# Filling two early waits of TensorE with unread products of the unit matrix in a four-part sequence kernel

## The chip, the cores and the metric
The kernel runs on one core of a Trainium2 chip. The metric is the device time of one execution in microseconds, lower is better; the time before is the median of three runs. The engines are TensorE (PE, with its weight loads as PEld), VectorE (DVE), ScalarE (ACT), GpSimd (POOL) and SyncE (SP), which issues most DMA transfers.

## What is computed
The input x has 4 sequences of 512 tokens and 256 features. Four parts follow each other, each added to x after a layer norm:

```python
x = x + _L0_attn_ref(_layernorm(x), w_project, w_out)        # causal, 16 heads of 16
x = x + _L0_ffn_ref(_layernorm(x), router_w, ..., expert_b)  # 8 experts, top 2 for each output feature
x = x + _L1_attn_ref(_layernorm(x), w_qkv, w_proj)           # 16 heads of 128, 4 key/value heads
x = x + _L1_ffn_ref(_layernorm(x), gate_W, ..., down_scales) # gated MLP 256 -> 2048 -> 256, 4-bit weights
```

Only the start of the first part is touched:

```python
qkv = jnp.einsum('bsd,od->bso', x, w_project)
att = jnp.einsum('bhqd,bhkd->bhqk', q, k) / math.sqrt(HEAD_DIM)
att = jnp.where(causal[None, None, :, :], jnp.float32(-1000000000.0), att)
att = jax.nn.softmax(att, axis=-1)
```

## The kernel before
`build` makes a unit matrix in f32 and in bf16 (`ident`, `identb`, lines 2353 to 2360) and then runs four parts, the first of them `layer0_attention`. A matrix product at more than bf16 precision is done as three bf16 products of high and low parts (`three`, lines 603 to 613), so the normalised rows, the projection weights, the queries and the keys are each split into a `_hi` (ScalarE) and a `_lo` (VectorE) tile.

Work that needs a PSUM bank for a short time is a list of pairs (kind, argument), and the banks 0, 1 and 7 (`MAXB`) are handed round in the list's order. PE, ScalarE and VectorE all walk through the same list (`work` and two functions `take`). For the first sequence the list is `START` (lines 247 to 249): two turned halves of the rows (`xT`), the queries and keys of four blocks of 128 features (`qk`, in the order 0, 2, 1, 3), then ten units of row maxima for head group 0 (`max`), two for group 1, the turned maxima of group 0 (`turn`), and eight more units for group 1. `PREPARE` is the first six of these pieces.

Before the loop over `START`, PE waits for the mask of GpSimd (`const`, line 601). `xT` waits for the four normalised blocks (line 616), `qk` for the parts of the turned rows (lines 608 and 609) and, before piece 2, for both parts of the projection weights (lines 750 to 752). Before the piece `len(PREPARE)` PE waits for constant rows, and in `max_scores` for the stacks of its head group (line 636). A unit of maxima multiplies stacked queries and keys, adds the mask as a product of `identb` and `maskneg` (line 648), and VectorE reduces the bank to maxima (line 928).

A stack holds the high and low parts of the queries (`qs`) or the keys (`ks`) of all heads in the rows that one product needs. It is made by DMA: SyncE stores the four tiles of queries and keys of blocks 0 and 2 to `scratch_q` and `scratch_k` (lines 470 to 477), each as soon as ScalarE or VectorE has made it, and reads them back (lines 478 to 483, and `stack_part`, lines 407 to 413). All of this is in the one queue of SyncE, in program order, and ahead of it stand the loads of x, of the projection weights and of the output weights, the zeros of the stacks (line 466) and their constant rows (line 468). Behind it come the stacks of group 1, the stores and stacks of the other two blocks (`copy_parts`, lines 484 to 487), and the maxima of group 0 (`shift_group`, line 488), which the first scores of `score_unit` wait for (line 718). The next weights (lines 493 to 498) are issued after that. The scores go to the banks 2 to 5; `STB` names 2 and 4, where the pairs begin.

Of the kernel before, what the change touches and what calls it, by code (L numbers as in the profile page):

```python
# [25 lines left out]
P = 128  # L26
# [216 lines left out]
def max_work(g):  # L243
    return [("max", (g, n)) for n in range(10)]
# [3 lines left out]
PREPARE = [("xT", 0), ("xT", 1)] + [("qk", m) for m in QK_ORDER]  # L248
# [3 lines left out]
def bank_work(first, last):  # L252

    def behind_turn(g, work):
        return work[:1] + [("turn", g)] + work[1:]
    def with_den(g, work, at):

        return work[:at] + [("den", (g - 1) % NG)] + work[at:]
    m, back, proj = max_work(2), [("back", 0), ("back", 1)], [("proj", 0), ("proj", 1)]
    if last:  # L260
        work = m[:5] + back[:1] + m[5:6] + back[1:] + m[6:8] + proj[:1] + m[8:9] + proj[1:] + m[9:]
    else:
        b, p = ([], []) if first else (back, proj)
        work = (m[:2] + PREPARE[:2] + m[2:3] + PREPARE[2:4] + m[3:4] + b[:1] + PREPARE[4:] + m[4:5] + b[1:] + m[5:7]
                + p[:1] + m[7:8] + p[1:] + m[8:])
    w = [
        [("v", 0), ("v", 1), ("turn", 1)] + work + ([("rT", 0), ("rT", 1)] if last else []),
        behind_turn(2, max_work(3)),
        behind_turn(3, max_work(0)),
        behind_turn(0, max_work(1)),  # L270
    ]
    w = [with_den(g, x, 3 if g == 0 else 2) if g or not first else x for g, x in enumerate(w)]
    return w[:2] + LAST_GROUPS if last else w
# [8 lines left out]
def ring(work):  # L282

    return [x for part in work for x in (part if isinstance(part, list) else [part]) if x[0] != "rt"]
# [16 lines left out]
def layer0_attention(nc, glob, A):  # L301
    X, ps, ident, identb = glob["X"], glob["ps"], glob["ident"], glob["identb"]
    passed_dve, passed_pool, passed_sp = glob["passed"]
    scratch_q, scratch_k = glob["scratch_q"], glob["scratch_k"]
    with ExitStack() as stack:
# [65 lines left out]

        MAXB, STB, PVB = (0, 1, 7), (2, 4), 6
        NB0 = len(MAXB)
        BATCH_WORK = sum(map(len, bank_work(False, False)))
        TOP0 = 14
        LATE = [("den", NG - 1), ("back", 0), ("back", 1), ("proj", 0), ("proj", 1)]

        def bank(n, width=BANK, off=0):
            return ps[:, n * BANK + off:n * BANK + off + width]
# [9 lines left out]
        def schedule(b, first, last):  # L389

            n = len(START) if first else len(START) - len(LATE) + BATCH_WORK * b
            turn = len(START) % NB0 if first else (len(START) - len(LATE)) % NB0
            for g, work in enumerate(bank_work(first, last)):
                yield g, in_group(work), n, turn
                n, turn = n + len(ring(work)), (turn + len(ring(work))) % NB0


        LAST_WORK = len(START) - len(LATE) + BATCH_WORK * (B - 1) + sum(len(ring(w)) for w in bank_work(False, True))
        assert BATCH_WORK % NB0 == 0, "a batch's work starts in the same bank"

# [19 lines left out]
        with nc.Block() as block:  # L420
# [179 lines left out]
            def _(pe):  # L600
# [73 lines left out]
                def first_router(n, u, parity):  # L674
# [5 lines left out]
                    pe.wait_ge(s_b3, 96 * (B if u == NU - 1 else B - 1))  # L680
                    pe.wait_ge(s_taken, n + 1 - NB0)
                    cols = slice(BANK * u, BANK * (u + 1))
# [10 lines left out]
                def work(b, n, parity, kind, arg, ahead, t_next=0):  # L693


                    reach(pe, s_taken, n + 1 - NB0)

# [45 lines left out]
                def queries_back(t, out):  # L743
# [2 lines left out]
                        mm = pe.transpose(out(P, P * q), o_raw[:, P * q:P * (q + 1)], ident[:, :])  # L746
                    return mm

                for n, (kind, arg) in enumerate(START):
                    if n == KC:  # L750
                        pe.wait_ge(wsplit_hi, 1)
                        pe.wait_ge(wsplit_lo, 1)
                    if n == len(PREPARE):
                        pe.wait_ge(s_ones, 16 * 10)
                    work(0, n, n % NB0, kind, arg, 0)

# [1676 lines left out]
```

## Time and profile before

| | us |
|---|---|
| median of 3 runs | 1122.26 (1119.94 to 1122.33) |
| profiled execution | 1122.76 |
| its span, from the first to the last instruction | 1121.0 |
| PE busy | 979.8 (87%) |
| DVE busy | 838.5 (75%) |
| ACT busy | 505.4 (45%) |
| POOL busy | 285.7 (25%) |

The profile is of one execution, whose time is 0.5 us above the median; 1.76 us lie outside its span. Busy times are sums over the instructions of an engine. PEclk is the clock granted to TensorE as a share of 2.4 GHz, so that 0.50 is 1.2 GHz; over the whole span its mean is 0.947. The record of that clock begins with its first entry and reads 1.00 in all that lies before it. Starts are in us from the beginning of the span.

### The profile page before, as it was taken

To read this page: it belongs to the slowest core of one execution; us is meant where nothing else is said; L and a number is where in the kernel's file an instruction comes from. 1 tells how busy PE (TensorE), PEld (TensorE's weight loads), DVE (VectorE), ACT (ScalarE), POOL (GpSimd) and SP (SyncE) were. 2 spreads that over 40 slices of the span, in tenths; PEclk is the share of its full clock that TensorE was granted. 3 is DMA by queue.
4 is the path that set the end of the run, shared out by engine and by line. 5 is a ranking of instruction groups with operands and counts; after the bars stand their busy time and mean duration, and the time that the engine had idled before them with its cause. 6 is when DMAs were issued, how large, how long until landed. Compare 5 with 4: busy or idle time off the path is not lost. (4 is left out here: it accounts for less than half of the span.)

```text
span 1121.0 us, 19913 instructions
## 1 busy us (share of the span) xinstructions
PE 979.8 (87%) x6885; PEld 578.7 (52%) x6960; DVE 838.5 (75%) x1560; ACT 505.4 (45%) x996; POOL 285.7 (25%) x324
## 2 busy tenths in 40 slices
PE   3798989797989788798696999899978999999997
PEld 1444545454546354364243584665755555655554
DVE  4777777663899989899997876857654777777765
ACT  2154545354675665664553515234222444444443
POOL 3343434441513131313350402213154200000000
PEclk9799999998989889798798999999979999999999
DMA  7522121200101001010000100001011000000000
GB/s 201 101 80 93 62 92 57 76 2 1 48 1 47 1 1 47 0 47 0 1 1 20 34 7 20 21 11 30 11 45 39 4 1 20 1 19 0 20 1 19
DMA packets 37087, 35.87 MB, mean 32 GB/s; under 512 B 8584, under 2 KB 33416, under 8 KB 37008
## 3 DMA queue, kind: packets, MB, share of 16 engines
q1 hardware_dynamic: 36048, 34.05, 10.5%
q10 hardware_dynamic: 960, 0.79, 0.5%
q8 instruction: 47, 0.77, 0.3%
q14 instruction: 32, 0.26, 0.1%
HBM read 27.28 MB, written 6.29 MB: 30 GB/s over the span
## 5 line engine op out<-in xcount | busy, mean ns | idle before, releaser
L928 DVE TENSOR_REDUCE bm<-ps 128x4 f32<-128x512 f32 x160 | 102.1, 684 | 31.2 <-PE ps L648 29.6
L827 ACT ACTIVATE pt<-ps 128x1024 f32<-128x1024 f32 (+1 forms) x96 | 82.0, 881 | 71.0 <-PE ps L724 70.6
L2216 ACT ACTIVATE g<-ps 128x512 f32<-128x512 f32 x64 | 38.2, 596 | 134.4 <-PE ps L2163 107.6
L2266 DVE SCALAR_TENSOR_TENSOR g<-g,ps 128x512 f32<-128x512 f32 x64 | 43.9, 686 | 54.7 <-ACT g L2216 54.4
L644 PE MATMUL ps<-ks,qs 96*128 96x512 bf16 (+3 forms) x256 | 67.9, 321 | 9.7 <-DMA ks<-scratch_k 5.4
L1720 PE MATMUL ps<-wp_hi,oT_hi 128*128 128x256 bf16 x256 | 71.2, 278 | 5.4 <-DVE oT_lo L1951 5.4
L591 POOL TENSOR_SCALAR_AFFINE_SELECT pt<-pt 128x256 f32<-128x256 f32 (+1 forms) x96 | 48.0, 506 | 108.9 <-ACT pt L827 108.4
L2179 PE MATMUL ps<-ew_hi,it_hi 128*128 128x256 bf16 x256 | 69.9, 273 | 6.0 <-DVE it_lo L2282 6.0
L179 POOL TENSOR_TENSOR mag_w<-stage 128x512 f32<-128x512 fp8e4 x24 | 26.4, 1100 | 180.9 <-DVE stage L166 180.9
L1720 PE MATMUL ps<-wp_lo,oT_hi 128*128 128x256 bf16 x256 | 71.2, 278 | 0.0
L1720 PE MATMUL ps<-wp_hi,oT_lo 128*128 128x256 bf16 x256 | 71.1, 278 | 0.0
L1351 ACT ACTIVATE far<-far 128x256 f32<-128x256 f32 x128 | 51.5, 407 | 41.8 <-DVE far L1472 41.8
L2179 PE MATMUL ps<-ew_hi,it_lo 128*128 128x256 bf16 x256 | 69.8, 273 | 0.0
L2179 PE MATMUL ps<-ew_lo,it_hi 128*128 128x256 bf16 x256 | 69.8, 273 | 0.0
L1486 DVE SCALAR_TENSOR_TENSOR X<-ps,cw,X 128x256 f32<-128x256 f32 (+1 forms) x128 | 61.9, 483 | 9.5 <-DVE X L1486 4.9
L204 PE MATMUL ps<-rw_hi,xr_hi 128*128 128x512 f32 x128 | 64.8, 507 | 2.0 <-ACTq L1360 1.5
L1155 POOL TENSOR_TENSOR wt<-lg,tourney 128x2048 f32<-128x2048 f32 x8 | 36.6, 4576 | 100.1 <-DVE tourney L1460 100.1
L1155 POOL TENSOR_TENSOR wt<-first_lg,tourney 128x2048 f32<-128x2048 f32 x7 | 31.9, 4550 | 98.9 <-DVE tourney L1460 98.9
L738 PE MATMUL ps<-pt,v 128*32 128x128 f32 (+3 forms) x512 | 49.2, 457 | 8.5 <-POOL pt L591 8.5
L724 PE MATMUL ps<-qs,ks 98*128 98x512 bf16 (+3 forms) x256 | 52.2, 307 | 3.2 <-DMA qs<-mt_lo 3.2
L1236 PE MATMUL ps<-first_lg,ties 128*128 128x256 bf16 x120 | 23.6, 333 | 33.1 <-ACT first_lg L1328 32.7
L206 PE MATMUL ps<-rw_hi,xr_lo 128*128 128x512 f32 x128 | 52.0, 406 | 0.0
(309 smaller groups left out, 2762.6 us busy)
## 6 DMA issues: line engine op xcount, KB each, us to landing
qs<-scratch_q SPq DMA_DIRECT2D x64, 64.0 KB, 2.6
ks<-scratch_k SPq DMA_DIRECT2D x52, 64.0 KB, 2.6
q_next<-in_w_qkv SPq DMA_DIRECT2D x4, 768.0 KB, 4.5
X<-in_x SPq DMA_DIRECT2D x4, 512.0 KB, 7.0
w_next<-in_router_w SPq DMA_DIRECT2D x4, 512.0 KB, 3.8
w_next<-in_expert_w SPq DMA_DIRECT2D x4, 512.0 KB, 4.6
p_next<-in_w_proj SPq DMA_DIRECT2D x4, 512.0 KB, 5.6
out<-X SPq DMA_DIRECT2D x8, 256.0 KB, 2.3
```

The source lines that it names most:

```text
L204: pe.matmul(out, x_hi(c), w_hi[:, c, cols], start=False, stop=False)
L206: mm = pe.matmul(out, x_lo(c), w_hi[:, c, cols], start=False, stop=(c == KC - 1))
L644: pe.matmul(ps[:, o + P * i:o + P * (i + w)], qs[0:SHIFT, h, P * j:P * (j + 1)], ks[0:SHIFT, h, P * k0:P * (k0 + w)], start=(i == 0), stop ...
L724: mm = pe.matmul(ps[:, c:c + w], ks[:, h, P * kt:P * (kt + 1)], qs[:, h, P * kt:], start=True, stop=True, skip_group_check=True)
L738: mm = pe.matmul(ps[HB * h:HB * (h + 1), PVB * BANK + P * kt:(PVB + 1) * BANK], v[:, kt, HG * g + h, :], pt[kt][:, h, :], start=(kt == 0), ...
L827: act.activation(pt[kt][:, heads[0]:heads[-1] + 1, :], src, ACT.Exp).then_inc(s_exp, 1)
L928: ins = dve.tensor_reduce(bm[:, 2 * g + i // 5, 4 * (i % 5):4 * (i % 5) + 4], src.rearrange("p (k q) -> p k q", k=4), AX_X, ALU.max)
L1155: pool.tensor_tensor(wt[:, :, :], lg[t % 2][:, :, :], over_experts(mid), ALU.subtract).then_inc(s_mid, 1)
L1351: act.activation(far[:, e, :], far[:, e, :], ACT.Copy, accum_out=cw[t % 2][:, e:e + 1]).then_inc(s_cw, 1)
L1486: dve.scalar_tensor_tensor(x, bank(4 + u, D, D * e), c_t[:, 2 * u + e:2 * u + e + 1], x, ALU.mult, ALU.add).then_inc(s_c, 1)
L1720: mm = pe.matmul(out, lhs[a](c), rhs[b_](c), start=(n == 0), stop=(n == 3 * chunks - 1), **kw)
L2179: mm = pe.matmul(bank(6 + t // 2, D, D * (t % 2)), a[m % 2][:, P * t:P * (t + 1)], w[2][:, m % 2, D * (m // 2):D * (m // 2 + 1)], start=(m ...
```

## The change
A function `keep_clocked(count)` issues products of `identb` with itself, 128 by 128 by 128 in bf16, into the first 128 columns of bank 4 (`STB[1]`). Each begins and ends its own accumulation, and nobody reads the result; the scores overwrite it later. It is called once before the loop over `START`, with 90 products, which PE issues after its wait for `const` and before its wait for the first normalised rows; and once with 80 products before piece `len(PREPARE)`, ahead of the waits for the constant rows and for the stacks of group 0. The products wait for nothing themselves. No other engine's program is changed.

```diff
+        FIRST_ROWS, FIRST_STACKS = 90, 80
...
+                def keep_clocked(count):
+
+                    for _ in range(count):
+                        pe.matmul(bank(STB[1], P), identb[:, :], identb[:, :], start=True, stop=True, skip_group_check=True)
+
+                keep_clocked(FIRST_ROWS)
                 for n, (kind, arg) in enumerate(START):
+                    if n == len(PREPARE):
+                        keep_clocked(FIRST_STACKS)
                     if n == KC:
                         pe.wait_ge(wsplit_hi, 1)
                         pe.wait_ge(wsplit_lo, 1)
```

## Rows read from the trace of the kernel before

**Rows 1.** The page: the chain that ended last, shares of the span by line.
```profile
PE ps L2163 13%; PE ps L2179 7%; POOL mag_w L179 0%; DVE it_lo L2282 0%; DVE xT_lo L2261 0%; POOL ew_hi L182 0%; POOL ew_lo L184 0%; ACT xT_hi L2209 0%; PE ps L2149 0%; DVE g L2266 0%; ACT g L2216 0%; POOL stage L175 0%; DVE stage L163 0%; DVE stage L166 0%; DVE stage L160 0%
```

**Rows 2.** Timeline to 14.6 us: start, duration, engine, line, operation, count, [idle before, releaser].
```profile
2.72 0.29 POOL L528 TENSOR_SCALAR_AFFINE_SELECT maskneg<-maskneg 128x128 bf16<-128x128 bf16 x1
...
11.03 1.75 DVE L1018 TENSOR_TENSOR first_lg<-first_lg 128x1536 bf16<-128x1536 f32 x1
...
11.25 1.94 PE L618 MATMUL ps<-ident,xn 128*128 128x128 f32 x8 [11.25 <-DVE xn L868]
...
13.90 0.58 PE L611 MATMUL ps<-xT_hi,first_lg 128*128 128x512 bf16 x1 [0.71 <-ACT xT_hi L786]
```

**Rows 3.** Timeline of PE, queries and keys: a pair early, a pair late.
```profile
15.56 0.64 PE L611 MATMUL ps<-xT_lo,first_lg 128*128 128x512 bf16 x1
15.99 1.06 PE L611 MATMUL ps<-xT_hi,first_lg 128*128 128x512 bf16 x2
...
19.30 0.38 PE L611 MATMUL ps<-xT_lo,first_lg 128*128 128x512 bf16 x1
19.52 0.60 PE L611 MATMUL ps<-xT_hi,first_lg 128*128 128x512 bf16 x2
```

**Rows 4.** Windows: length, busy PE, PEld, DVE, ACT, POOL, PEclk, DMA share, GB/s.
```profile
14.00:19.00 5.00, 5.00 (x13) 1.68 (x13) 1.24 (x2) 0.60 (x1) 4.91 (x9) 1.00 0.91 186
21.90:25.90 4.00, 0.00 (x0) 0.00 (x0) 0.70 (x2) 0.58 (x1) 0.00 (x0) 1.00 0.47 135
27.20:32.80 5.60, 5.53 (x30) 3.57 (x31) 4.80 (x8) 0.00 (x0) 0.00 (x0) 0.50 0.81 144
33.00:36.20 3.20, 2.10 (x16) 0.88 (x13) 3.13 (x11) 0.00 (x0) 0.00 (x0) 1.00 1.10 172
36.40:39.60 3.20, 3.20 (x18) 1.67 (x19) 3.20 (x6) 0.00 (x0) 0.00 (x0) 0.50 1.16 139
43.10:46.40 3.30, 3.19 (x14) 1.98 (x15) 0.00 (x0) 1.02 (x1) 2.70 (x5) 0.50 0.15 57
```

**Rows 5.** SP's issues by time; landings of ones_row; KB and us to landing of two.
```profile
13.40 1.23 SPq L468 DMA_DIRECT2D ks<-ones_row  x2
17.28 0.35 SPq L476 DMA_DIRECT2D scratch_q<-qk_hi  x1
20.57 0.32 SPq L476 DMA_DIRECT2D scratch_k<-qk_lo  x1
21.02 1.76 SPq L412 DMA_DIRECT2D qs<-scratch_q  x4
...
DMA to landing us min/median/max: 5.8/5.8/5.9
...
scratch_q<-qk_hi SPq DMA_DIRECT2D x1, 128.0 KB, 2.7
qs<-zeros SPq DMA_DIRECT2D x4, 128.0 KB, 7.9
```

**Rows 6.** Timeline: the first product of the maxima and VectorE's ten reductions behind it.
```profile
27.27 0.59 PE L644 MATMUL ps<-ks,qs 96*128 96x512 bf16 x1 [5.43 <-DMA ks<-scratch_k]
28.00 6.13 DVE L928 TENSOR_REDUCE bm<-ps 128x4 f32<-128x512 f32 x10 [4.80 <-PE ps L648]
```

**Rows 7.** Timeline: the first scores, and VectorE behind the value projection.
```profile
43.21 1.01 PE L724 MATMUL ps<-qs,ks 98*128 98x512 bf16 x2 [3.20 <-DMA qs<-mt_lo]
46.75 0.69 DVE L885 COPY v<-ps 128x512 f32<-128x512 f32 x1 [3.67 <-PE ps L611]
```

**Rows 8.** Timeline of PE: products of 128 columns at either clock.
```profile
28.71 0.31 PE L644 MATMUL ps<-ks,qs 96*128 96x128 bf16 x1
28.82 0.32 PE L648 MATMUL ps<-maskneg,identb 128*128 128x128 bf16 x1
...
61.95 0.40 PE L724 MATMUL ps<-qs,ks 98*128 98x128 bf16 x4
62.19 0.27 PE L644 MATMUL ps<-ks,qs 96*128 96x256 bf16 x1
```

## The prediction

> **What bounds the kernel now.** I read the page first. TensorE (PE) has the most busy time, and the chain that ended last runs through the matmuls of the last stage, so it says nothing of the first microseconds [rows 1]. The change sits there, so I followed the first 50 us in order of time instead, looking at each step for what ended the wait before it. The first transposes start at 11.25 us, when VectorE (DVE) has normalised the rows; the 24 matmuls for queries and keys start at 13.90 [rows 2]. They are 0.43 us apart until 19.3 and 0.22 us apart after that [rows 3]: 512 columns at 1.2 GHz and at 2.4 GHz. The record of the granted clock names no level below 1.00 in 14 to 19 us [rows 4], so there the spacing is what I believe. By that record the clock was up until 25.9 and half in 27.2 to 32.8 [rows 4]. The two waits of PE that the change fills are 0 to 11.25 and some 5.4 us until 27.27, where the first product of layer 0's row maxima waits for the stacks [rows 6].
>
> What stands between 19 and 27.27 is the queue of SyncE (SP). It stores four tiles to scratch, the first at 17.28 and the fourth at 20.57, and then issues their eight reads as stacks from 21.02 on, in order, 1.8 us for each four [rows 5]. PE starts 27.27 - 21.02 = 6.25 us after the first read is issued. From 28.00 on DVE is the bound: ten reductions in 6.13 us without a gap between them (0.61 us apart), and it is busy for 3.13 of 3.20 us and for all of 3.20 in the two windows after that [rows 4, 6]. The wait of PE before 43.21 is for the turned maxima of group 0, which SP issues behind the stacks of groups 2 and 3, in the same queue [rows 7]. I see nothing after 20 us that depends on a fixed time: the first loads have gone, and the next weights are issued behind the chain. So what the chain gains by 28 us is carried to the end about one for one.
>
> **The change, part by part.** It adds 170 matmuls of 128 columns with their weight loads, and moves nothing.
>
> Block 1, 90 products. PE is released when the mask is made, at 2.72 + 0.29 = 3.01 us [rows 2]. At the low clock a 128-column bf16 product follows the one before it after 0.107 us (28.71, 28.82); at the high clock four of them start within 0.24 us (61.95 to 62.19), so 0.06 us each [rows 8]. The rows show the clock rise 5.3 us after dense work began (13.90 to 19.2), 5.6 (27.2 to 32.8) and 3.3 (43.1 to 46.5, where the copy of the values then begins) [rows 3, 4]. From 3.05 that is 6.4 to 8.7 us, when 31 to 53 products are done; the other 59 to 37 take 3.5 to 2.2 us. The block ends at 9.9 to 10.9, before the rows at 11.25: no delay.
>
> What a high clock would save. The transposes would be shorter, but the low parts also wait for w_lo (11.03 + 1.75 = 12.78) [rows 2], so the first qk product comes 0.2 us earlier, at 13.7. Twelve products lead to the key half that SP needs: 0.43 x 12 = 5.1 us at the low clock, 0.22 x 12 = 2.6 at the high one with a wait of 0.05 for the second low part. They end at 16.35 instead of 19.0: 2.65 us earlier.
>
> What is late next. I do not carry these 2.65 us over, because SP's stores would meet a full queue. The zeros and constant rows are issued up to 14.6; the constant rows landed 5.8 and 5.9 us after issue, at 19.2 and 19.9, and the first store, issued at 17.28, took 2.7 us to 20.0, right behind them [rows 5]. The DMA engines are 0.91 busy in 14 to 19 us [rows 4]. Issued at 15.9, the first store would stand behind the same transfers, so I take it to land at 20.0 still. The first read is then issued at 20.0 instead of 21.02: a gain of 1.0 us, with 2.65 as the other end if the stores don't queue. This also makes the result tolerant. SP has issued the fourth store (20.57 + 0.32) 1.9 us after the twelfth product ended, so any end up to 18.1 gives the whole 1.0.
>
> Block 2, 80 products. The 24 products end by 19.0 (21.7 before). At 0.06 us the block takes 4.8 us, to 23.8; the stacks come at 26.25. No delay, and 2.5 us of idle left, in which the clock may fall or not: in 21.9 to 25.9 PE was idle and the clock was still up, and low from 26.0 [rows 4]. If it is up at 26.25, the first unit (one product of 512 columns and a mask) is ready some 0.28 us sooner, from 0.73 us between 27.27 and 28.00 to 0.45. All further units are DVE's: at the low clock its reductions already had no gaps, so their cover is complete and they are worth nothing. I take half, 0.15.
>
> A last term is bounded from both sides. The projection of the values runs at the low clock from 43.2 to 46.4 at least, and DVE waits 3.67 us for it [rows 4, 7]. With the pause before it kept, the clock there may return sooner or later than in this execution: up to 1.6 us less (half of 3.3) or 1.1 more (half of 5.6 - 3.3). I take 0, as nothing in the change decides it.
>
> Extra instructions to load: pairs of weight load and product follow each other 0.06 us apart where they are short [rows 8], so PE is not starved there, and here it has slack; bounds 0 to 0.3 (the slack of block 1 is 0.35), taken 0. Sum: 1.0 + 0.15 = 1.15 us. The profiled execution took 1122.76 us, with a span of 1121.0 and 1.76 around it, 0.5 over the median of 1122.26. From the median: 1121.1.
>
> A rule that speaks against the change: the eight transposes at 11.25 are all that PE does between block 1 and 13.7. In 33.0 to 36.2 PE was busy for 2.10 of 3.20 us and the clock fell all the same [rows 4]. The Trainium skill, "TensorE: Matmul & The Clock Gate", Part 4 (PE-mode transpose), says that transposes don't count as busy the way matmuls do. By that rule the gap would run from 10.9 to 13.7, and the clock could be lost before the work it is meant for; what that gives is the second rival.
>
> **The rivals.**
> *The stores don't queue.* The first lands 2.7 us or less after issue although the zeros are under way, and all of 2.65 + 0.28 = 2.9 us is gained: 1119.3. For it: transfers are spread over 16 engines, and some may be free sooner. Against it: landings of 5.8 and 7.9 us for all that was issued between 6 and 14.6 [rows 5].
> *The clock falls again before 13.7.* The rows show a fall some 4.2 us after dense work ended (21.8 to 26.0) and one out of sparse work [rows 4]; 4.2 us from 9.9 to 10.9 is 14.1 to 15.1, and sooner if the transposes are no more than an interruption, so this may well happen. If it returns 3.3 us after 13.7, at 17.0, the twelfth product ends at 17.9 and the 1.0 us stands. If it returns 5.6 us after, at 19.3, it ends at 18.8, and 0.2 to 0.3 is left: 1122.0. The forecast holds in between. The Trainium skill, same page, Part 1, says that the number of matmuls at the low clock differs from run to run of one kernel; by that the executions would spread between these.
> *Slower: the products of the unit matrix don't raise the clock.* Then block 1 takes 90 x 0.107 = 9.6 us, to 12.7, and delays the transposes by 1.45; block 2 follows 24 products that end near 23.1 and takes 4.8 to 8.6 us, to 27.9 to 31.7, against stacks at 28.7. It decides from 28.7 on: 1.45 if the clock is up by then (1123.7), 4.4 if not (1126.7), middle 1125.2. Against it: the clock rose at 39.6 out of a stretch in which the mask's product with the same unit matrix was a part of every unit [rows 4, 8].
>
> **How the numbers follow.** About 0.2% (2.2 us) can be told from no change. Forecast, 1121.1: 0.60. No queueing, 1119.3: 0.17. Clock lost and late, 1122.0: 0.15. Overrun, 1123.7 to 1126.7: 0.08. The last term (-1.6 to +1.1) goes with each, and can carry a case over either bound. The range runs from 1119.1 (near the first rival) to 1123.5 (forecast plus 1.1 and the 1.3 by which the runs differ), leaving out most of the overrun. Faster by over 0.2%: most of the first rival and a little of the forecast, 0.20; slower: 0.09; within: 0.71.
>
> **What would show it.** Right: unit products start near 3.05 and end before 11.25; the 512-column spacing at 14 to 16 us is 0.22; the first scratch store, issued near 15.9, takes some 4 us to land; the first stack read is issued near 20.0; the first product of the maxima near 26.25; DVE's reductions still 0.61 apart. Wrong: a first read before 19.5 (no queueing), a spacing of 0.43 beyond 18 us (clock lost), the maxima starting as soon as block 2 ends (overrun), or a PE start well after 3.05 (instructions late). The largest risk is the landing of the first store, of which one execution is all I have.

## The result, and the profile after

The changed kernel took 1118.59 us (median of 6 runs, 1116.62 to 1639.85), the kernel before 1121.1 on the same chip (6 runs). The run of 1639.85 us was disturbed, with a mean granted clock of 0.55, and the ratio is taken without it: 0.9971, 95% interval 0.9957 to 0.9985. That is 3.2 us less (2.5 by the two medians), where 1.15 were forecast. The time is 0.5 us below the range.

In the first 28 us of the profiled execution the two blocks and the first reduction came near the forecast. The clock was not up for the first queries and keys, and the first store was issued at 17.33 us instead of 15.9. Timeline of the changed kernel, with the columns of [rows 2]; the rows answer [rows 2, 5, 6]. A line number above 374 is one higher than before, above 750 nine higher.

```profile
3.07 7.21 PE L753 MATMUL ps<-identb 128*128 128x128 bf16 x90 [3.07 <-POOL maskneg L529]
...
6.69 1.41 DVE L863 BATCH_NORM_STATS2 stats<-X 128x6 f32<-128x256 f32 x4 [0.93 <-DMA X<-in_x]
...
11.62 1.09 PE L619 MATMUL ps<-ident,xn 128*128 128x128 f32 x8 [1.34 <-DVE xn L877]
...
17.32 0.72 PE L612 MATMUL ps<-xT_hi,first_lg 128*128 128x512 bf16 x2
...
17.33 0.36 SPq L477 DMA_DIRECT2D scratch_q<-qk_hi  x1
...
19.86 0.32 SPq L477 DMA_DIRECT2D scratch_k<-qk_lo  x1
...
20.32 0.81 SPq L413 DMA_DIRECT2D qs<-scratch_q  x2
...
20.90 4.63 PE L753 MATMUL ps<-identb 128*128 128x128 bf16 x80
26.55 0.38 PE L645 MATMUL ps<-ks,qs 96*128 96x512 bf16 x1 [1.02 <-DMA ks<-scratch_k]
...
27.02 3.08 DVE L937 TENSOR_REDUCE bm<-ps 128x4 f32<-128x512 f32 x5 [4.60 <-PE ps L649]
```

Both blocks are done before what they wait for. The first stack read is issued at 20.32 instead of 21.02, and VectorE's first reduction starts 0.98 us earlier than at 28.00 [rows 6]. Windows of the same kernel, columns as in [rows 4]:

```profile
3.00:10.30 7.30, 7.21 (x90) 7.04 (x90) 4.11 (x12) 1.97 (x2) 1.28 (x3) 1.00 0.94 308
10.80:14.10 3.30, 1.09 (x8) 0.95 (x10) 3.15 (x6) 1.08 (x2) 0.65 (x3) 1.00 1.13 311
14.30:17.50 3.20, 3.17 (x8) 1.13 (x8) 0.54 (x2) 0.60 (x1) 3.14 (x2) 0.50 1.04 202
17.70:25.50 7.80, 7.80 (x96) 5.88 (x94) 2.40 (x4) 1.79 (x3) 1.72 (x7) 1.00 0.53 159
26.50:31.10 4.60, 3.81 (x28) 1.91 (x28) 4.08 (x7) 0.00 (x0) 0.00 (x0) 1.00 0.88 170
41.60:48.20 6.60, 5.81 (x26) 3.76 (x27) 1.13 (x6) 1.02 (x1) 5.14 (x10) 0.50 0.29 110
```

The clock rose inside block 1 (the 90 products took 7.21 us, where 0.107 us each would be 9.6), was lost again for 14.3 to 17.5, and came back for the rest of the queries and keys. It was up for the first maxima, and low throughout 41.6 to 48.2. In the kernel before it had returned at 46.5. VectorE's two copies of the values show what this did:

```profile
45.99 0.69 DVE L894 COPY v<-ps 128x512 f32<-128x512 f32 x1 [3.95 <-PE ps L612]
48.51 0.69 DVE L894 COPY v<-ps 128x512 f32<-128x512 f32 x1 [1.82 <-PE ps L612]
```

Before, they started at 46.75 [rows 7] and 48.06. So the lead of 0.98 us is a lag of 0.45 at 48.5 us: in this execution nothing of the start's gain is left. Yet its span is 1117.2 us against 1121.0. Most of the difference arises later, at places that the change doesn't touch: the instruction of VectorE that starts at 206.07 us in the kernel before starts at 207.97 in the changed one, that of 224.68 at 224.69, that of 273.17 at 271.88 and that of 1100.15 at 1096.33.

One of them is the last sequence of the attention stage. SyncE's issues there, first before, then after:

```profile
206.96 3.20 SPq L412 DMA_DIRECT2D ks<-scratch_k  x4
210.44 3.86 SPq L515 DMA_DIRECT2D stage<-b_part  x6
214.51 0.42 SPq L494 DMA_DIRECT2D w_next<-in_router_w  x1
```

```profile
208.85 1.82 SPq L413 DMA_DIRECT2D ks<-scratch_k  x4
210.95 3.86 SPq L516 DMA_DIRECT2D stage<-b_part  x6
215.02 0.42 SPq L495 DMA_DIRECT2D w_next<-in_router_w  x1
```

And TensorE's wait for the masked scores, which GpSimd makes behind a cast of those next weights; again before, then after:

```profile
221.21 1.93 PE L738 MATMUL ps<-pt,v 128*32 128x512 f32 x8 [3.50 <-POOL pt L591]
```

```profile
221.76 1.39 PE L739 MATMUL ps<-pt,v 128*32 128x512 f32 x8 [2.15 <-POOL pt L592]
```

The cast itself, before, then after:

```profile
219.76 1.04 POOL L543 CAST rw_hi<-w_next 128x1024 fp32r<-128x1024 f32 x1 [7.73 <-DMA w_next<-in_expert_w]
```

```profile
220.31 1.04 POOL L544 CAST rw_hi<-w_next 128x1024 fp32r<-128x1024 f32 x1 [6.38 <-DMA w_next<-in_expert_w]
```

The four issues of `ks` took 1.38 us longer before (3.20 against 1.82), and the wait was 1.35 us longer (3.50 against 2.15). The cast starts 12.80 us after the first of these issues before, and 11.46 after. What fell onto them shows in the DMA queues between 206 and 209.5 us in the kernel before (packets, MB, share):

```profile
q8 instruction: 1, 0.02, 2.2%
q14 instruction: 1, 0.01, 1.3%
```

Queue 8 is taken to bring TensorE's program: the kernel before has 47 of its packets and the changed one 49, of 16 KB each (0.77 MB in 47), and with 170 products the program is longer by 340 instructions (a weight load and a product each). Queue 14 brings smaller pieces of program, of 8 KB; it has 32 packets in both kernels, and one falls near here in both (208.7 us before, 210.9 after). In the changed kernel no packet of queue 8 falls between 206 and 216 us. The experiments test whether that is the cause.

### The profile page after: what moved, and what is told of

Read it like the earlier page. It is cut to its first block and busy times, and to the rows that moved or that the text cites. A ratio compares the mean times of both kernels' runs of the same rounds, so it can differ in the third digit from the quotient of the medians.

```text
span 1117.2 us, 20251 instructions
## 1 busy us (share of the span) xinstructions
PE 989.0 (89%) x7054; PEld 590.2 (53%) x7130; DVE 838.5 (75%) x1560; ACT 505.8 (45%) x996; POOL 285.1 (26%) x324
```

## The experiments

Each kernel had 12 executions over five rounds, beside 17 to 35 of the kernel before on the same chip (whose median was 1120.7 to 1122.5). "Place" is by how many instructions TensorE's later program is moved, with whole packets of 256 taken off. "First reduction" is that of the maxima in the profiled execution, against 28.00.

| kernel | place | first reduction | median us | ratio, 95% |
|---|---|---|---|---|
| before_late | 0 | -1.11 | 1121.98 | 1.0003 (0.9990 to 1.0016) |
| late_128_thin | 0 | +0.52 | 1122.28 | 1.0007 (0.9994 to 1.0021) |
| after_270_128_thin | 0 | -0.92 | 1121.55 | 1.0009 (0.9997 to 1.0021) |
| again | 84 | -0.93 | 1118.36 | 0.9975 (0.9963 to 0.9987) |
| after_late | 84 | -1.25 | 1118.55 | 0.9970 (0.9957 to 0.9982) |
| thin_170 | 84 | +0.63 | 1118.83 | 0.9982 (0.9971 to 0.9992) |
| late_170_thin | 84 | +0.14 | 1119.02 | 0.9978 (0.9964 to 0.9992) |
| late_42_thin | 84 | -0.50 | 1119.69 | 0.9977 (0.9965 to 0.9990) |
| bridged | 152 | -0.33 | 1121.40 | 1.0005 (0.9990 to 1.0020) |
| bridged_rows_late | 152 | -1.63 | 1121.95 | 1.0007 (0.9994 to 1.0019) |
| thin_204 | 152 | +1.36 | 1121.72 | 0.9998 (0.9986 to 1.0010) |
| late_204_thin | 152 | +0.76 | 1122.01 | 1.0011 (0.9999 to 1.0022) |
| after_34_thin | 152 | -0.77 | 1118.91 | 0.9979 (0.9967 to 0.9991) |
| stacks_only | 160 | -0.61 | 1120.05 | 0.9981 (0.9965 to 0.9997) |
| rows_only | 180 | -0.37 | 1119.49 | 0.9985 (0.9970 to 0.9999) |
| after_270_42_thin | 0, then 84 | -1.27 | 1120.54 | 0.9980 (0.9965 to 0.9995) |
| late_42_and_86_thin | 84, then 0 | -0.55 | 1119.91 | 0.9983 (0.9969 to 0.9997) |
| scores_too | 84, then 204 | -1.16 | 1120.07 | 0.9987 (0.9975 to 0.9999) |

Into before_late and after_late a delay of 1.07 us is put behind that first reduction. The expectations name their theories by letters: A, what the first 28 us gain is carried to the end one for one; B, the start makes the whole 2.9 us or so; L, the clock differs in later stages; F, the place of TensorE's program.

### The parts of the change, and the queue

again is the changed kernel unedited. The other two leave out one block:

```diff
-        FIRST_ROWS, FIRST_STACKS = 90, 80
+        FIRST_ROWS, FIRST_STACKS = 90, 0   # rows_only
+        FIRST_ROWS, FIRST_STACKS = 0, 80   # stacks_only
```

> The changed kernel once more, unedited, for more executions and a second profile. Theory A (the start gives about 1 us, and the rest of what was measured is where the clock happens to fall later on): the ratio to the kernel before comes nearer to 1, about 0.9990, and a second profile again has SP's first stack read near 20.3 or 20.0 against 21.02 before. Theory B (the start gives all of 2.9 us in most executions, and the profiled one was a bad case in which the clock fell at 14.2): the ratio stays near 0.9972, and this profile has the key stores near 17.2 and 17.9 and the first stack read near 18.4.

> Block 1 alone (90 products, no block 2). Both theories give block 1 nearly all of the start's gain: ratio within 0.0003 of the changed kernel's. If block 2 is worth more than the 0.15 us of the prediction (a clock that is up when the maxima start, and what follows from it), this one is slower than the changed kernel by 0.3 us or more, and the first reduction comes 0.73 us behind the first product of the maxima instead of 0.47.

> Block 2 alone (80 products ahead of the stacks, no block 1). Theory A: 0.15 to 0.3 us faster than before, ratio 0.9998. Theory B the same. A rival C, that the gain comes from a clock that is high in the maxima and in what follows and not from the queries and keys: ratio near the changed kernel's, 0.998 or less.

The result repeats. Each half alone gives about half of it or more (0.9985 and 0.9981), where block 1 was expected to give nearly all and block 2 next to nothing (0.9998). With these intervals neither is told apart from the whole, nor from a half.

bridged keeps the clock up into the queries and keys, by 20 more products ahead of the wait for the low parts of the weights:

```diff
-        FIRST_ROWS, FIRST_STACKS = 90, 80
+        FIRST_ROWS, BRIDGE, FIRST_STACKS = 104, 20, 80
...
                     if n == KC:
+                        keep_clocked(BRIDGE)
                         pe.wait_ge(wsplit_hi, 1)
```

> The changed kernel with 104 products ahead of the rows and 20 more between the transposes and the first product of the queries, so that PE has little pause before it and the clock should not fall at 14. It asks where the chain goes once PE is early: the twelfth product should end near 16.4 to 16.9 and the first store be issued near 16.0. If the stores queue behind the zeros and constant rows, as predicted, that store lands no sooner than 19.7, and the first stack read is issued then: about 1.0 us before the 21.02 of before, ratio 0.9990. If they don't queue, the store lands by 18.7, the first stack read is issued near 18.5 and the maxima start near 24.8: 2.7 us gained, ratio 0.9975.

SyncE's issues in its timeline:

```profile
16.09 0.35 SPq L477 DMA_DIRECT2D scratch_q<-qk_hi  x1
...
18.11 0.32 SPq L477 DMA_DIRECT2D scratch_k<-qk_lo  x1
20.61 1.73 SPq L413 DMA_DIRECT2D qs<-scratch_q  x4
```

The stores went out 1.2 us earlier than in the kernel before (first at 17.28), the first read at 20.61 all the same: it waits for the stores behind the loads, as the prediction had it. The surprise is the total, equal to the kernel before. bridged_rows_late takes the loads out of the stores' way:

```diff
-                for b in range(B):
+                def rows_of(b):
                     sp.dma_start(X[:, b, :, :], ...)
-                    if b:
-                        continue
+                for b in range(1):
+                    rows_of(b)
...
                 copy_parts(0, [START.index(("qk", m)) for m in range(4)], 1)
+                for b in range(1, B):
+                    rows_of(b)
```

> The bridged kernel with the loads of the rows of sequences 1 to 3 (1.5 MB) issued behind the stores of blocks 1 and 3, where SP waits in any case, instead of ahead of the zeros. In the bridged kernel the first store was issued at 16.09 and the first stack read only at 20.61, although SP had issued the fourth store by 18.43. If what stands in the DMA queue ahead of the stores held it (the step of the prediction), the store now lands 1.7 us after it is issued, the first read follows the fourth store at 18.5, and the maxima start near 24.9 instead of 27.20: 2.3 us less at the start, ratio 0.9985 against the bridged kernel's 1.0005. If the stores are slow for another reason, the first read stays near 20.6. The rows have to land before VectorE's statistics at 41 us; if they crowd out the stack reads of groups 2 and 3, the first scores come later than 43.

```profile
17.93 0.32 SPq L478 DMA_DIRECT2D scratch_k<-qk_lo  x1
18.38 1.76 SPq L413 DMA_DIRECT2D qs<-scratch_q  x4
...
26.37 1.89 DVE L941 TENSOR_REDUCE bm<-ps 128x4 f32<-128x512 f32 x3 [5.88 <-PE ps L652]
```

The first read comes 0.45 us after the last store, and the first reduction 1.63 us earlier than before. So the queueing is shown: with the rows of the other sequences behind the stores it is gone. But the total doesn't follow (1.0007).

### Is a microsecond at 28 us carried to the end?

before_late and after_late put 1.07 us of unread statistics into VectorE's program, right behind the first reduction:

```diff
                     take(0, n, n % NB0, kind, arg, 0)
+                    if n == len(PREPARE):
+                        for j in range(3):
+                            dve.bn_stats(glob["stats1"][:, 0, j, :], X[:, 0, j, :])
```

> The kernel before with three more statistics instructions on VectorE, of rows that nobody reads, after the first reduction of the maxima: VectorE is the bound there, so everything after 28 us comes about 1.05 us later (3 x 0.35). Theory A (what the start gives is carried on one for one, and the later stages take the same time whenever they begin): ratio 1.0009. Theory L (the later stages take longer or shorter by where TensorE's clock falls and rises in them, and this depends on when the chain before them ends): the 1.05 us aren't added as they are; the ratio is off 1.0009 by more than 0.0007, on either side.

> The changed kernel with the same three instructions of VectorE: the gain of about 1 us that the profiles show at the start is given back, and the clock in the first 28 us stays as the change makes it. Theory A: the changed kernel's 0.9975 plus 0.0009, so 0.9984. If the 1 us at 28 us was all there was and the rest chance: 1.0000. Theory L: not additive, off 0.9984 by more than 0.0007; with the start of the later stages back where it was before, nearer to 1.0 than 0.9984.

1.0003 and 0.9970, where carrying it would add 0.0009 to 1 and to about 0.9973: neither moved. An interval of 0.0013 to either side doesn't exclude a full microsecond in one of them, but the group at place 152 says the same: its first reductions are spread from -1.63 to +1.36, and the earliest has no shorter a time than the latest.

The profile of before_late shows more, since nothing of its program differs up to 26 us:

```profile
20.07 1.76 SPq L412 DMA_DIRECT2D qs<-scratch_q  x4
...
26.89 0.69 DVE L928 TENSOR_REDUCE bm<-ps 128x4 f32<-128x512 f32 x1 [4.70 <-PE ps L648]
27.50 1.07 DVE L1023 BATCH_NORM_STATS2 stats<-X 128x6 f32<-128x256 f32 x3
28.48 1.87 DVE L928 TENSOR_REDUCE bm<-ps 128x4 f32<-128x512 f32 x3
```

This is the unchanged start, and it is 0.95 us ahead of [rows 5] at the first read and 1.11 ahead of [rows 6] at the first reduction. The record of its granted clock has the rise at 17.4, that of the kernel before at 19.2. In all ten profiled executions whose start is unchanged up to the first read, the rise lies from 16.8 to 19.2 and the first read from 19.94 to 21.02, at 20.50 in the mean. The six whose start is the changed kernel's up to there (changed, again, after_late, scores_too, rows_only, after_34_thin) have 20.32, 20.64, 20.24, 20.38, 20.88 and 20.55, a mean of 20.50 as well. The first reduction is at 28.00, 26.89, 26.73 and 27.08 where the program is unchanged up to it (before, before_late and the two after_270 kernels), a mean of 27.18, and at 27.02, 27.07, 26.75 and 26.84 with the change (changed, again, after_late, scores_too), a mean of 26.92. So on average the change doesn't bring the first read forward, and the first reduction by 0.3 us. That is the size of what the clock saves in the first unit, 0.73 us before (27.27 to 28.00) and 0.47 after (26.55 to 27.02), but four executions on either side, the unchanged ones spread over 1.3 us, don't tell it from 0. The 0.98 is against a late execution.

scores_too gives TensorE 60 further products in the wait ahead of the first scores, against the low clock in the projection of the values:

```diff
+                keep_clocked(60)
                 pe.wait_ge(const_v, 2)
```

> The changed kernel with a third block of 60 products behind the maxima, while PE waits for the turned maxima of group 0 (38.7 to 42.4 us in the profile of the changed kernel). There the clock was low from 41.5 to 48.3, over the value projection. Theory A: the projection takes some 2.5 us instead of 5, VectorE's first copy of the values comes at 44.5 to 45 instead of 46.0, and the mask work of GpSimd behind its ties (ready near 48.6) then sets the pace: 1 to 2 us less than the changed kernel, ratio 0.996. Theory L: the copy comes as early, but the total moves by another amount, since the stages behind start at another time: anything from 0.9955 to 0.9995.

In its profile VectorE was 2.0 us ahead of the kernel before at 52 us, and at the end 2.3 ahead (spans of 1118.7 and 1121.0); its ratio is no better than that of again. The time isn't made here either.

Up to 38 us scores_too is the changed kernel, and in its profile the clock stayed up from 8.4 to 28.9 us. This is the execution that the prediction describes:

```profile
16.09 0.36 SPq L477 DMA_DIRECT2D scratch_q<-qk_hi  x1
...
20.38 1.73 SPq L413 DMA_DIRECT2D qs<-scratch_q  x4
```

The first store was issued near the forecast 15.9 and landed 4.2 us later (4.4 in bridged), at 20.3 us (20.5). The first read followed at 20.38, no earlier than an unchanged start has it in the mean (20.50): behind the loads the stores gain nothing from the clock.

### Clock or place?

thin_170 and thin_204 have the products of the changed kernel and of bridged, but of one column:

```diff
-                        pe.matmul(bank(STB[1], P), identb[:, :], identb[:, :], ...)
+                        pe.matmul(bank(STB[1], 1), identb[:, :], identb[:, 0:1], ...)
```

> The changed kernel's 170 products with one column each instead of 128: PE's program has the same instructions at the same places, but PE is hardly busy with them. Asked after three pairs with one PE program each came out alike whatever else was changed: the changed kernel and the one with VectorE late (1118.4 and 1117.8 us in the mean), before and before with VectorE late (1121.1 and 1121.7), the two bridged ones (1121.7 and 1121.9). Theory F (how far PE's program is moved decides, since PE's instructions come in by 16 KB transfers all through the kernel, and the loops are fetched from other places): ratio near 0.9973 though the clock is low until 17 us or later. Theory L (what the clock does at the start decides, by where the later stages then begin): ratio 0.9995 to 1.0005.

> The bridged kernel's 204 products with one column each. Theory F: as the bridged kernel, 1.0005, and so 0.003 slower than the kernel of 170 thin products. Theory L: both thin kernels alike, within 0.001 of each other and of before.

Timeline of thin_170:

```profile
3.06 2.56 PE L753 MATMUL ps<-identb 128*128 128x1 bf16 x90 [3.06 <-POOL maskneg L529]
...
15.56 0.63 PE L612 MATMUL ps<-xT_lo,first_lg 128*128 128x512 bf16 x1
15.99 1.06 PE L612 MATMUL ps<-xT_hi,first_lg 128*128 128x512 bf16 x2
...
28.63 1.89 DVE L937 TENSOR_REDUCE bm<-ps 128x4 f32<-128x512 f32 x3 [5.46 <-PE ps L649]
```

90 thin products take 2.56 us, the spacing of the queries and keys is 0.43 us as in [rows 3], and the first reduction comes 0.6 us later than before. Nothing is left of what the products were for, and 0.9982 of the time remains. after_34_thin adds 34 thin products (`keep_clocked(34, 1)`) to the changed kernel, behind block 2, which gives it the place of bridged:

> The changed kernel with 34 more products of one column behind block 2, where PE has over 2 us to spare: the start runs as in the changed kernel (first product of the maxima near 26.6), but PE's program behind it lies where the bridged kernel's lies (204 products). Theory F: ratio 1.0005, the gain of the changed kernel is gone. Theory L: ratio 0.9973, as the changed kernel.

It should have lost the gain by F, and didn't: this is the one kernel that speaks against it. The kernels that follow isolate the place. late_170_thin has all its products behind block 2, thin, and nothing ahead of the rows; the others change only the number:

```diff
-        FIRST_ROWS, FIRST_STACKS = 90, 80
+        FIRST_ROWS, FIRST_STACKS = 0, 170   # or 42, 128, 204; one column each
```

> The 170 added instructions of the change, but all of them behind block 2 (ahead of the first matmul of the maxima) and of one column each: about 4.6 us (170 at the 27 ns of thin_170's rows) inside the 5.43 us in which TensorE waits there for ks. TensorE's clock is not raised by them and nothing of the first 28 us moves. The first reduction of the maxima stands then where it stands in the kernel before (28.0, within 0.3 us). From there on TensorE's instructions lie in the program exactly where the change puts them. Theory F (most of the gain comes from where the added instructions push the later program, and so from the moments at which TensorE fetches instructions): 1118.5 to 1119.5 us, ratio 0.998, the gap at the last sequence's mask around 217 us about 2.4 us and no issue of SP over 0.75 us between 145 and 590 us. Theory A (the gain is what the first 28 us gain, by the clock and the earlier reads): 1121.1 us, ratio 1.000. Were the products before the rows needed for the effect (the loads and casts of the start, beside which they fetch), it would be 1121 us too, but with the gap at 217 us already short.

> late_170_thin with 128 products in place of 170 (256 instructions, a whole packet of the fetch). 128 by 27 ns is 3.5 us, inside the 5.43 us of TensorE's wait for ks. The first reduction of the maxima stays at 28.0 (0.3 us). Position theory: the later packets begin at the same instructions as in the kernel before, one of them arrives near 208 us, SP's issue of ks from scratch_k there takes over 3 us (four together), the gap of the last sequence's mask near 217 us is 3.3 us or more, and the time is 1121 us, ratio 0.9995 to 1.0005. Presence theory (any such products there help, by what they leave in TensorE's queues or in the clock): 1119 us, ratio 0.998.

> late_170_thin with 42 products (84 instructions: the same place within a packet as 340, one packet earlier). 42 by 27 ns is 1.1 us of the wait of 5.43. The first reduction stays at 28.0. Position theory: packets begin at the instructions where the change has them, none arrives while SP issues the last sequence's reads near 207 to 213 us (four of ks together 1.8 us), the gap near 217 us is about 2.4 us, and the time is 1118.5 to 1119.5 us, ratio 0.998. Number theory (the effect grows with the count of products): a quarter of late_170_thin's, 1120.4 us, ratio 0.9995.

> late_170_thin with 204 products (408 instructions, 152 beyond a packet). 204 by 27 ns is 5.5 us, as long as the wait of 5.43, so the first reduction comes at 28.0 to 28.4. Position theory as bridged and thin_204 have it (a packet arrives at 212 to 216 us, beside SP's last issues for the last sequence, the gap near 217 us is 3.3 us or more): 1121.2 us, ratio 1.000. As after_34_thin has it, with the same later positions (gap 2.8 us): 1119 us, ratio 0.998. One of the two groups is then explained by its start and not by the positions.

Timeline of late_170_thin (a few records of its 170 products are missing):

```profile
20.86 4.34 PE L753 MATMUL ps<-identb 128*128 128x1 bf16 x166
27.41 0.59 PE L645 MATMUL ps<-ks,qs 96*128 96x512 bf16 x1 [2.21 <-DMA ks<-scratch_k]
...
28.14 2.51 DVE L937 TENSOR_REDUCE bm<-ps 128x4 f32<-128x512 f32 x4 [5.86 <-PE ps L649]
```

TensorE waits for `ks` behind them, the clock is low (0.59 us for 512 columns), the first reduction stands at 28.14, and the ratio is 0.9978. The gain needs neither the clock nor an earlier start. Then the sharpest pair. 128 products are one packet of 256 instructions, and 42 are 84 instructions, the same place as 340. The larger number gave nothing (1.0007) and the smaller one all (0.9977). Their starts differ as well, with the first reduction at 28.52 and at 27.50 us, but thin_170 kept 0.9982 with a first reduction at 28.63. late_204_thin, at place 152, has no gain either (1.0011). The issues near 210 us, late_128_thin and then late_42_thin:

```profile
209.83 3.35 SPq L413 DMA_DIRECT2D ks<-scratch_k  x4
```

```profile
210.01 1.83 SPq L413 DMA_DIRECT2D ks<-scratch_k  x4
```

and TensorE's wait at the masked scores, in the same order:

```profile
224.31 1.08 PE L739 MATMUL ps<-pt,v 128*32 128x512 f32 x4 [3.74 <-POOL pt L592]
```

```profile
223.03 1.47 PE L739 MATMUL ps<-pt,v 128*32 128x512 f32 x8 [2.27 <-POOL pt L592]
```

Between 206 and 216 us a packet of queue 8 arrived in late_128_thin and none in late_42_thin. Over all the kernels, the issues, the cast and the wait in the profiled execution are:

| place ahead of 270 us | four issues of ks, us | from the first of them to the cast, us | wait at the masked scores, us |
|---|---|---|---|
| 0 (5 kernels) | 3.20, 2.74, 3.35, 1.83, 2.72 | 12.80, 12.23, 13.04, 11.68, 12.42 | 3.50, 2.00, 3.74, 2.38, 2.19 |
| 84 (7 kernels) | 1.82 or 1.83 | 11.42 to 11.57 | 1.31 to 2.27 |
| 152 (4) | 1.82 or 1.83 | 12.76 to 12.85 | 3.46 to 3.55 |
| 152, after_34_thin | 1.82 | 12.77 | 2.55 |
| 160, 180, 204 (3) | 1.82 or 1.83 | 12.21, 12.37, 12.29 | 2.90, 3.06, 2.98 |

(Place 0 in the order before, before_late, late_128_thin, after_270_42_thin, after_270_128_thin.) The cast is early in all seven kernels at 84. At place 152 it isn't the issues of `ks` that are long; there a packet arrives at 212.9 to 217.3 us, beside the issues behind them (in bridged the issue of `in_expert_w`, which the cast waits for, took 1.90 us).

Four waits are shorter than the cast would make them: those of before_late, after_270_128_thin, again and after_34_thin. There TensorE reached the wait later, 11.67 to 11.69 us after the first issue of `ks`, where it is 10.75 to 10.77 in all others. In these four, and in no other, the granted clock was 0.50 in a stretch between 214.7 and 218.8 us.

So the place moves the time. The six kernels with place 84 throughout have 0.9970 to 0.9982, the three new ones with place 0 throughout 1.0003 to 1.0009. The meeting with SyncE's issues is one way in which it does, and not the only one: after_34_thin has the place of the other four at 152, its packet at 213.4 us and a cast as late as theirs, and is fast. What makes it fast no run shows.

How much arises here the profiles tell too. Taken are the instructions of VectorE that start at 206.07, 224.68, 648.16, 848.51 and 1100.15 us in the kernel before, and the same ones in the others (one profile of each):

| kernels | 206 to 225, us (mean) | 648 to 849, us (mean) | 206 to 1100, mean |
|---|---|---|---|
| place 0 throughout (4) | 17.19 to 18.86 (18.0) | 199.53 to 200.34 (200.0) | 892.0 |
| place 84 throughout (6) | 15.80 to 16.92 (16.7) | 197.97 to 199.45 (198.3) | 888.4 |
| 152 (4) | 18.58 to 18.67 (18.6) | 198.10 to 199.30 (198.7) | 891.8 |
| after_34_thin | 18.22 | 198.31 | 889.5 |

Of the 3.6 us between the first two rows, 1.4 arise ahead of 225 us, at the issues and the cast, and 1.7 between 648 and 849 us. What shortens that later stretch wasn't tested.

### Where in the kernel?

Two kernels change the place on one side of 270 us only, by thin products in five late units of the attention stage, each in the bank that its unit overwrites; a third has 128 there, a whole packet, and leaves every place as before:

```diff
                     reach(pe, s_taken, n + 1 - NB0)
+                    for _ in range(thin):
+                        pe.matmul(bank(MAXB[parity], 1), identb[:, :], identb[:, 0:1], ...)
...
-                    work(B, LAST_WORK + i, ..., NG * B + 1)
+                    work(B, LAST_WORK + i, ..., NG * B + 1, (8, 8, 8, 9, 9)[i])
```

> The kernel before with 42 one-column products spread over the five late units of the attention stage (8, 8, 8, 9, 9, ahead of each unit's matmuls, in the bank that the unit then overwrites, near 270 us, where TensorE waits 0.4 to 1.4 us ahead of each of the last groups; 42 by 27 ns is 1.1 us in all, so at most some tenths of a us are added). Packets begin as in the kernel before until there, as in late_42_thin behind it. If the 2.4 us lie ahead of 225 us (the issue of ks and the gap near 220 us): 1121 to 1121.5 us, ratio 1.000, gap 3.5 us. If they lie behind 270 us (matmuls of the experts that wait for a packet): 1119 us, ratio 0.998, with the gap at 3.5 us all the same.

> late_42_thin with 86 more one-column products over the same five late units (17, 17, 17, 17, 18; 2.3 us in all, of which up to 1 us may come on top of the waits there). Packets begin as in late_42_thin until about 270 us, as in the kernel before behind it. If the 2.4 us lie ahead of 225 us: 1119 to 1120 us, ratio 0.998 to 0.999, gap 2.3 us. If they lie behind 270 us: 1121.5 to 1122.5 us, ratio 1.0005 to 1.0015, with the gap at 2.3 us.

> after_270_42_thin with 128 products in place of 42, over the same five late units (25, 25, 26, 26, 26): a whole packet of 256 instructions, so all packets ahead of and behind them begin where the kernel before has them. 128 by 27 ns is 3.5 us over waits of 0.4 to 1.4 us ahead of each unit, so some tenths to 1.5 us may be added. Position theory (a share of the gain on each side): 1121 to 1122.5 us, ratio 1.000 to 1.001. If products at this place help by themselves: 1119 to 1120 us, ratio 0.998.

after_270_42_thin (place 0, then 84) has 0.9980, late_42_and_86_thin (84, then 0) 0.9983, and the control 1.0009. So products at that point don't help by themselves. That each side should hold the whole doesn't add up, while half on either side (0.9989 each) lies within both intervals; how it is shared stays open. The profile of late_42_and_86_thin doesn't settle it: from 648 to 849 us it has 198.23, like the kernels of place 84, though its place there is 0. The profile of after_270_42_thin adds a caution:

```profile
208.25 1.83 SPq L413 DMA_DIRECT2D ks<-scratch_k  x4
210.35 4.18 SPq L516 DMA_DIRECT2D stage<-b_part  x6
```

Its packet came at 209.9 us, between two groups of issues, and its cast came 11.68 us after the first issue of `ks` (12.80 in the kernel before), though the place there is that of the kernel before. The place doesn't fix the meeting; some tenths of a microsecond in the issues do too. In after_34_thin the meeting was not missed, so this doesn't explain it.

## Why the prediction was wrong

*The order of the start: right for the most part.* Forecast were unit products from 3.05 to 9.9 to 10.9 (3.07 to 10.28), 4.8 us for block 2 (4.63), the first product of the maxima at 26.25 (26.55), the first reduction 1.15 us earlier (0.98), and reductions 0.61 us apart (3.08 for five). The queueing of the stores is shown by bridged and bridged_rows_late. Not as forecast were the first store, issued at 17.33 and not near 15.9, and the spacing of the products at 14 to 16 us, 0.43 and not 0.22. The rows landed later than in the profile before (first statistics at 6.69), so no query or key product started before 13.9.

*The step that failed* is the term "Extra instructions to load", "bounds 0 to 0.3, taken 0". It asked only whether TensorE would be starved while it runs the 170 products, and it shut out a gain. The 340 instructions also move everything behind them against the packets in which TensorE's program is brought, and that is worth 2.5 us here: 0.9978 in late_170_thin and 0.9977 in late_42_thin, which do nothing for the clock or the reads. How they do it is shown in part: of the 3.6 us by which the profiles at place 0 and 84 differ, 1.4 go with the cast near 220 us, the rest lies behind it, and after_34_thin, fast at a place where four others are slow, stays open. A bound from the trace of the kernel before would have been more than 1 us to either side: four issues took 3.20 us in one place, where others of the kind took 1.76 [rows 5].

*A second step gave a gain that was not there*: the 1.0 us from "21.02 to 20.0". Both ends were off. The 21.02 was read off one execution, in which the clock rose at 19.2, the latest of ten (16.8 to 19.2); unchanged starts have the first read at 20.50 in the mean. The prediction says that "one execution is all I have", but of the landing of a store. And the stores behind the loads landed at 20.3 and 20.5 instead of 20.0 where the clock was up, with the read at 20.38 (scores_too) and 20.61 (bridged). The six starts with the change have 20.50 in the mean, so the term is 0 and not 1.0. The 0.15 for the first unit measured 0.26 (0.73 to 0.47 us), the most that is seen of the start's gain. The Trainium skill, "TensorE: Matmul & The Clock Gate", Part 1, says that the number of matmuls at the low clock differs from run to run of one kernel. The prediction applied that to the changed kernel alone, and the ten unchanged starts, with a rise from 16.8 to 19.2 us, show it for the kernel before as well.

*The second rival was met, in the profiled execution.* The clock was lost ahead of the queries and keys, at 14.2, after a stretch in which TensorE did eight transposes of 1.09 us in all, and came back at 17.6. The first read stood at 20.32 all the same, as the prediction had worked out for a return at 17.0. The Trainium skill, same page, Part 4 (PE-mode transpose), says that transposes don't count as busy in the way of matmuls; the trace agrees, as the clock read 1.00 up to 14.1 and 0.50 from 14.3 on. It doesn't prove it, since TensorE was also idle for 2.2 of the 3.3 us of that window. Nor is it lost each time: of the six profiles with block 1 and this gap, five have the fall, at 13.3 to 14.2 us, and in scores_too the clock stayed up over the same eight transposes.

*The other rivals fell.* The stores do queue, and block 1 took 7.21 us with the clock raised on the way, not 9.6.

*Overdrawn too* was "what the chain gains by 28 us is carried to the end about one for one". The projection of the values, whose term (-1.6 to +1.1) was taken as 0, cost 1.43 us in the profiled execution, from a lead of 0.98 to a lag of 0.45, and as much in again (from 0.93 ahead to 0.50 behind). By the ratios, the three kernels with full products at place 84 (0.9971, 0.9975, 0.9970) stand 0.0007 below the three with thin ones (0.9982, 0.9978, 0.9977): 0.8 us for the change's own purpose, which with intervals of 0.0013 on each isn't told from 0 or from 1.15. Part of the miss in microseconds is the base: 1122.26 in the three runs first given, 1121.1 beside the changed kernel.

## What to carry to other kernels

Where an edit adds or removes instructions on the engine with the longest program, test it against a control with the same number of instructions that do nothing, and with a number that makes whole packets: here 42 idle products gave 0.23%, and 128 gave nothing. One such control isn't enough: two kernels with the same place, after_34_thin and late_204_thin, had 0.9979 and 1.0011. A gain of the size of 0.3% is not evidence for its intended cause. And before a gain is read off one profile at a place that depends on the clock's rise, see where that rise falls in several executions: here the first read moved by 1.1 us with nothing edited ahead of it.

## What the runs showed of the hardware

What is taken to be TensorE's program comes in packets of 16 KB on a DMA queue of its own, 47 in 1121 us. Two more come with 170 products (340 instructions). With 128 products, 256 instructions, there were 48, and the later ones fell where they had fallen: one begins 1.1 us after the first issue of `ks` near 208 us, before and in late_128_thin. That fits 256 instructions in a packet, and by 16 KB for them each has 64 bytes; the Trainium skill, "Vector Engine (DVE) Microarchitecture Reference", section 1.2, gives the same width for an instruction.

While such a packet arrives, SyncE can take 1 to 2 us for one issue that takes 0.4 otherwise. Four issues took 3.20 us (before) and 3.35 (late_128_thin) with a packet, and 1.82 and 1.83 without (changed, late_42_thin). In the 20 profiles 206 issues behind 25 us took over 1.0 us, and every one of them overlaps a packet of program, 195 one of queue 8 and 11 one of queue 14 alone. That SyncE should be slowed by a fetch for TensorE I had not expected. How one delays the other no run shows.

TensorE itself can stop too. In the changed kernel and in late_170_thin, at 596 us, in a run of products that waits for nothing shown, with a packet at 597.2:

```profile
596.18 0.40 PE L1781 MATMUL ps<-tourney 128*32 128x128 bf16 x15 [1.36 <-issue]
```

In the kernel before there is such a wait of 1.67 us ahead of 721.39 instead. The gain isn't made by these: the changed kernel has another of 1.14 us ahead of 653.91, so its two add up to more than the one before.

A product of one column with its weight load takes 26 to 28 ns here (2.56 us for 90, 3.34 for 128), against 0.08 us for the 90 full ones of block 1 on average and 0.058 for the 80 of block 2.
